# Folded queries: fp32 matmuls replaced by three fp32r passes on split operands

## The chip, the cores and the metric

One core of one Trainium2 chip. The metric is the device time of a launch in microseconds: 888.79 us before, the median of 3 runs (887.5 to 888.91).

## The reference, cut to what matters

Cross attention of 16 sequences of 56 rows on contexts of 1500 rows, then a block with self attention and a mixture of experts.

```python
def xattn(query, key, value, mask, Wq, Wk, Wv, Wo):       # H = 16, DQK = 64, D = 128
    q = jnp.einsum('...i,hio->...ho', query, Wq)
    k = jnp.einsum('...i,hio->...ho', key, Wk)
    v = jnp.einsum('...i,hio->...ho', value, Wv)
    logits = jnp.einsum('...ihj,...khj->...hik', q, k) / sqrt(56)
    probs = softmax(where(mask, logits, -inf))
    return einsum('...hij,...jhk->...ihk', probs, v).reshape(..., H * 64) @ Wo

x = x + xattn(_layernorm(x), ctx_1024, ctx_1024, mask, Wq, Wk, Wv, Wo)
x = x + ffn(_layernorm(x), ...)    # self attention, router, top 2 of 8 experts
```

## The kernel before

Wq and Wk of each head are multiplied once into a 128x128 matrix (`a_w`), so the scores are `(xn @ a_w[h]) @ ctx.T` and the keys are never projected. `fold_queries` makes the first product, in fp32, for a pair of sequences (120 columns, with a gap of 8) and four heads at a time; ScalarE and VectorE then split the result into a high and a low fp32r part, `q_hi` and `q_lo`. The scores and the values take three fp32r matmuls each: high times high and the two mixed products. A step of TensorE turns a block of one sequence's probabilities (`turn`), makes a chunk of the next sequence's scores (`score`) and weighs values (`weigh`); 24 such steps make a sequence, of which the last three have no scores. In every second sequence the folds of a later pair stand in these (`FOLD_AT`), those of the first pair in the opening. The normal rows are transposed into PSUM in the opening and copied out by VectorE (`xnT`).

Of the kernel before, what the change touches and what calls it, by code (L numbers as in the profile page):

```python
# [5 lines left out]
ALU = mybir.AluOpType  # L6
ACT = mybir.ActivationFunctionType
AX_X = mybir.AxisListType.X
F32 = mybir.dt.float32
F32R = mybir.dt.float32r  # L10
# [4 lines left out]
B, SQ, D = 16, 56, 128  # L15
SK = 1500
H, DH = 16, 64
# [21 lines left out]
PAIRS = B // 2  # L39
ROW2 = 64  # L40
ROWS = ROW2 + SQ
# [3 lines left out]
SCALE = float(1.0 / SQ ** 0.5)  # L45
LN_EPS = 1e-5
RSQRT_SEED, NEWTON_STEPS = 0x5F3759DF, 3
HEADS_FOLD = 4
# [13 lines left out]
FOLD_ORDER = (3, 0, 1, 2)  # L62
# [26 lines left out]
def xattn_ffn_kernel(nc: bass.Bass, t, out):  # L89

    ctx, cross, folding = ExitStack(), ExitStack(), ExitStack()
    with ctx:
# [3 lines left out]
        def sb(name, shape, dtype=F32):  # L96

            return cross.enter_context(nc.sbuf_tensor(name, shape, dtype))
# [5 lines left out]
        def sem(name):  # L104
            return ctx.enter_context(nc.semaphore(name))
# [32 lines left out]
        att_inv, aoT = kept("att_inv", [D, ROWS]), kept("aoT", [D, ROWS])  # L138


        a_w = sb("a_w", [D, H, D])
        xnT = sb("xnT", [128, PAIRS, D])
        raw_kT = sb("raw_kT", [D, SK])
        raw_mask = [sb(f"raw_mask{i}", [TR, SK], U8) for i in range(RAW_MASKS)]
        bias_rows = [sb(f"bias_rows{i}", [TR, SK], BF16) for i in range(MASKS - 1)]
# [78 lines left out]
        def bank(name):  # L224
            return ctx.enter_context(nc.psum_tensor(name, [128, 512], F32))
# [3 lines left out]
        pT = [bank(f"pT{i}") for i in range(2)]  # L229
        misc = [bank(f"misc{i}") for i in range(2)]  # L230
        banks = scores + outT
# [13 lines left out]
        s_wqk2 = sem("s_wqk2")  # L245
        s_folded = sem("s_folded")
        s_xn = sem("s_xn")
        s_xT, s_xT_used = sem("s_xT"), sem("s_xT_used")
        s_raw_kT, s_raw_v = sem("s_raw_kT"), sem("s_raw_v")
        s_raw_mask = [sem(f"s_raw_mask{i}") for i in range(RAW_MASKS)]  # L250
        s_kT_hi, s_kT_lo, s_v_hi, s_v_lo = sem("s_kT_hi"), sem("s_kT_lo"), sem("s_v_hi"), sem("s_v_lo")
# [144 lines left out]
        def _(pe):  # L396

            def fold_weights(which, g):

                part, rows = g in (1, 2), slice(DH * (g >= 2), DH * (g >= 2) + DH)  # L400
                w1, w2 = (w_vo[:, 0], w_vo[:, 1]) if which else (w_q, w_k)
                if which:
                    pe.wait_ge(s_wvo, 32)
                    pe.wait_ge(s_q_lo, 4)
                    if g >= 2:
                        pe.wait_ge(s_folded, len(banks) + g - 1)
                else:
                    pe.wait_ge((s_wqk, s_wqk2)[part], 32)
                o = misc[g % 2] if which else banks[g]
                for k in range(HEADS_FOLD):  # L410
                    mm = nc.tensor.matmul(o[:, k * D:(k + 1) * D], w1[rows, part, k, :], w2[rows, part, k, :],
                                          start=True, stop=True)
                mm.then_inc(s_fold, 1)

            def fold_queries(pair, k):

                g = FOLD_ORDER[k]
                if k >= 2:
                    pe.wait_ge(s_q_lo, 4 * pair + k - 1)
                elif pair >= 2 and k == 0:  # L420
                    pe.wait_ge(s_rope, 2 * (pair - 1))
                elif pair >= 2:
                    pe.wait_ge(s_twice, pair - 1)
                for i in range(HEADS_FOLD):
                    mm = nc.tensor.matmul(misc[k % 2][:, i * ROWS:(i + 1) * ROWS], a_w[:, HEADS_FOLD * g + i, :],  # L425
                                          xnT[:, pair, 0:ROWS], start=True, stop=True)
                mm.then_inc(s_q, 1)

            def score(b, d):

                i, c, n = d // NCH, d % NCH, CHUNKS * b + d
                q, ks = b % 2, slice(c * CH, c * CH + CH)
                if i == 0:
                    pe.wait_ge(s_kT_lo, NCH * b + c + 1)
                if c == 0 and i % 2 == 0:
                    pe.wait_ge(s_q_lo, 4 * (b // 2) + min(i // 2 + 2, 4))
                if n >= 2:
                    pe.wait_ge(s_masked, n - 1)
                o = scores[n % 2][0:TR, 0:CH]
                nc.tensor.matmul(o, q_hi[q][:, i, :], kT_hi[:, ks], start=True, stop=False)  # L440
                nc.tensor.matmul(o, q_lo[q][:, i, :], kT_hi[:, ks], start=False, stop=False)  # L441
                nc.tensor.matmul(o, q_hi[q][:, i, :], kT_lo[:, ks], start=False, stop=True).then_inc(s_scores, 1)  # L442
# [299 lines left out]
            for i in range(PAIRS):  # L742
                pe.wait_ge(s_xn, i + 1)
                mm = nc.tensor.transpose(pT[i // 4][:, (i % 4) * D:(i % 4) * D + D], xn[:, i, :], ident[:])
                if i % 4 == 3:
                    mm.then_inc(s_xT, 1)

            pe.wait_ge(s_folded, len(banks))
            pe.wait_ge(s_xT_used, 2)
            for k in range(2):  # L750
                fold_queries(0, k)
            for d in range(CHUNKS):
                score(0, d)
                if d in QUERIES_AT:
                    fold_queries(0, QUERIES_AT[d])
                if d in WEIGHTS_FOLD_AT:
                    fold_weights(1, WEIGHTS_FOLD_AT.index(d))
# [22 lines left out]
        def _(act):  # L780

            def take_weights(which, g):

                act.wait_ge(s_fold, len(banks) + g + 1 if which else FOLD_ORDER.index(g) + 1)
                rows = slice(HEADS_FOLD * g, HEADS_FOLD * (g + 1))
                if which:
                    nc.scalar.copy(b_w[:, rows, :], misc[g % 2][:]).then_inc(s_folded, 1)
                else:
                    nc.scalar.activation(a_w[:, rows, :], banks[g][:], ACT.Copy, scale=-SCALE).then_inc(s_folded, 1)

            def split_keys(b, c):

                if c == 0:
                    act.wait_ge(s_raw_kT, 16 * (b + 1))
                if b:
                    act.wait_ge(s_scores, CHUNKS * b - NCH + c + 1)
                ks = slice(c * CH, (c + 1) * CH)
                nc.scalar.copy(kT_hi[:, ks], raw_kT[:, ks]).then_inc(s_kT_hi, 1)

            def split_values(b, c):  # L800
                if c == 0:
                    act.wait_ge(s_raw_v, 16 * (b + 1))
                if b:
                    act.wait_ge(s_pv, UNITS * b - NT + V_TILES * (c + 1))
                vs = slice(c * VP, (c + 1) * VP)
                nc.scalar.copy(v_hi[:, vs], raw_v[:, vs]).then_inc(s_v_hi, 1)  # L806

            def take_queries(pair, k):

                act.wait_ge(s_q, 4 * pair + k + 1)  # L810
                for two in range(2):
                    for part, (o, folded) in enumerate(query_parts(q_hi[two], pair, k, two)):
                        ins = nc.scalar.copy(o, folded)
                ins.then_inc(s_q_hi, 1)
# [201 lines left out]

            for g in FOLD_ORDER:
                take_weights(0, g)
            for c in range(NCH):
                split_keys(0, c)  # L1020
            for k in range(2):
                take_queries(0, k)
                split_values(0, k)
# [33 lines left out]
        def _(dve):  # L1057
# [38 lines left out]
                nc.vector.tensor_scalar(xn[:, i, :], x_rows[:, i, :], moments[:, i, 0:1], nrm[:, 1, i:i + 1],  # L1096
                                        ALU.subtract, ALU.mult).then_inc(s_xn, 1)

            for half in range(2):
                dve.wait_ge(s_xT, half + 1)  # L1100
                nc.vector.tensor_copy(xnT[:, 4 * half:4 * half + 4, :], pT[half][:]).then_inc(s_xT_used, 1)

            def split_first_keys(b, c):

                dve.wait_ge(s_kT_hi, NCH * b + c + 1)
                ks = slice(c * CH, (c + 1) * CH)
                nc.vector.tensor_tensor(kT_lo[:, ks], raw_kT[:, ks], kT_hi[:, ks], ALU.subtract) \
                    .then_inc(s_kT_lo, 1)

            for c in range(NCH):  # L1110
                split_first_keys(0, c)

            def split_queries(pair, k):

                dve.wait_ge(s_q_hi, 4 * pair + k + 1)
                for two in range(2):
                    for (o, folded), (high, _) in zip(query_parts(q_lo[two], pair, k, two),
                                                      query_parts(q_hi[two], pair, k, two)):
                        ins = nc.vector.tensor_tensor(o, folded, high, ALU.subtract)  # L1119
                ins.then_inc(s_q_lo, 1)  # L1120
# [90 lines left out]
            def largest(c):  # L1211

                _, odds, _, _, _, _ = routing(c)
                dve.wait_ge(s_logits, c + 1)
                then(nc.vector.tensor_reduce(gate_sum[0:ROWS], odds, AX_X, ALU.max))
                nc.vector.tensor_tensor(odds, odds, gate_sum[0:ROWS].unsqueeze(2).to_broadcast(R), ALU.subtract) \
                    .then_inc(s_lmax, 1)
# [555 lines left out]
```

## Time and profile before

| what | value |
|---|---|
| time, median of 3 runs | 888.79 us (887.5 to 888.91) |
| the profiled execution | 887.06 us, span 884.9 us |
| TensorE (PE) busy | 854.5 us, 97% of the span |
| its weight loads (PEld) | 740.9 us, 84% |
| VectorE (DVE) busy | 613.3 us, 69% |
| ScalarE (ACT) busy | 561.3 us, 63% |
| GpSimd (POOL) busy | 572.4 us, 65% |
| mean granted TensorE clock | 0.997 |

A matmul in fp32 leaves two records of MATMUL and two of LDWEIGHTS in the trace, one in fp32r leaves one of each. The records overlap, since the engine is pipelined, so the sum of their durations is more than the time that they take together. Ends of matmuls are modelled.

### The profile page before, as it was taken

How to read it: one execution, taken by the hardware profiler on the slowest of the kernel's cores; microseconds unless marked ns; L12 is line 12 of the kernel's file. 1: busy time of each engine (PE TensorE's matmuls, PEld its weight loads, DVE VectorE, ACT ScalarE, POOL GpSimd, SP SyncE). 2: the span in 40 equal slices, each digit the busy share in tenths (PEclk: the TensorE clock that was granted, in tenths of full speed). 3: DMA queues.
4: the chain of work that ended last, by engine and by line, in shares of the span. 5: the costliest groups of instructions: out<-in, count | busy, mean ns of one | idle time of the engine just before them, and what ended most of it. 6: DMA issues, size and time to landing. Idle time of an engine off the chain costs nothing.

```text
span 884.9 us, 15572 instructions
## 1 busy us (share of the span) xinstructions
PE 854.5 (97%) x5384; PEld 740.9 (84%) x5384; DVE 613.3 (69%) x1722; ACT 561.3 (63%) x1095; POOL 572.4 (65%) x517
## 2 busy tenths in 40 slices
PE   4989999999999999999999999999999999999997
PEld 4679888988898888888898889888988887878896
DVE  5677766667676767776777667767777677578554
ACT  3467674757576666656676667665767576675753
POOL 3666766875687477757675767576857665356654
PEclk9999999999999999999999999999999999999999
DMA  7241213121312121222222212221220121300000
GB/s 238 73 139 33 84 50 104 33 92 36 95 38 82 50 79 53 65 68 64 69 62 72 62 62 65 67 63 61 66 74 23 49 102 50 125 1 1 0 11 11
DMA packets 26695, 56.90 MB, mean 64 GB/s; under 512 B 3458, under 2 KB 20650, under 8 KB 26618
## 3 DMA queue, kind: packets, MB, share of 16 engines
q1 hardware_dynamic: 26618, 55.91, 20.3%
q8 instruction: 43, 0.70, 0.3%
q14 instruction: 34, 0.28, 0.1%
HBM read 55.44 MB, written 0.46 MB: 63 GB/s over the span
## 4 chain that ended last, share of the span: by engine, by line
PE 88%; DVE 3%; issue 3%; ACT 3%; DMA 1%; POOL 1%; SPq 1%; ACTq 0%; DVEq 0%; POOLq 0%
PE pT L453 17%; PE outT L468 8%; PE scores L440 8%; PE outT L470 8%; PE outT L469 8%; PE scores L442 8%; PE scores L441 8%; PE misc L425 3%; PE misc L480 3%; PE pT L697 1%; DMA raw_v<-in_ctx 1%; PE scores L673 1%; PE pT L698 1%; PE pT L699 1%; PE scores L675 1%
## 5 line engine op out<-in xcount | busy, mean ns | idle before, releaser
L1152 DVE TENSOR_TENSOR p_lo<-pT,p_hi 125x512 fp32r<-125x512 f32 (+1 forms) x384 | 238.3, 621 | 183.6 <-ACT p_hi L830 181.3
L830 ACT CAST p_hi<-pT 125x512 fp32r<-125x512 f32 (+1 forms) x384 | 203.4, 534 | 226.7 <-PE pT L453 225.9
L1561 POOL TENSOR_SCALAR p_rows<-p_rows,inv 128x1500 f32<-128x1500 f32 x112 | 171.3, 1531 | 175.1 <-DVE inv L1147 173.3
L1134 DVE CUSTOM_DVE_ANT_0 p_rows<-scores,bias_rows 128x500 f32<-128x500 f32 x336 | 224.7, 669 | 8.4 <-PE scores L442 8.3
L453 PEld LDWEIGHTS pT<-ident,p_rows 128*125 128x125 f32 x1344 | 193.9, 187 | 33.3 <-DVE p_lo L1152 13.8
L453 PE MATMUL pT<-ident,p_rows 128*125 128x128 f32 x1344 | 215.6, 277 | 5.3 <-DVE p_lo L1152 5.0
L821 ACT ACTIVATE p_rows<-p_rows,min_all 128x1500 f32<-128x1500 f32 x112 | 174.1, 1554 | 17.5 <-DVE min_all L1142 17.4
L1554 POOL TENSOR_SCALAR bias_rows<-raw_mask 128x1500 bf16<-128x1500 uint8 x112 | 161.5, 1442 | 21.6 <-DVE xn L1096 12.3
L440 PE MATMUL scores<-kT_hi,q_hi 128*128 128x500 f32 x336 | 158.7, 472 | 6.0 <-DVE q_lo L1119 2.8
L468 PE MATMUL outT<-p_hi,v_hi 125*128 125x512 f32 (+1 forms) x384 | 147.1, 383 | 0.1
L470 PE MATMUL outT<-p_hi,v_lo 125*128 125x512 f32 (+1 forms) x384 | 140.6, 366 | 0.0
L469 PE MATMUL outT<-p_lo,v_hi 125*128 125x512 f32 (+1 forms) x384 | 140.2, 365 | 0.0
L442 PE MATMUL scores<-kT_lo,q_hi 128*128 128x500 f32 x336 | 131.2, 391 | 0.0
L441 PE MATMUL scores<-kT_hi,q_lo 128*128 128x500 f32 x336 | 131.0, 390 | 0.0
L1679 POOL TENSOR_TENSOR act_lo<-act_f,act_hi 128x448 fp32r<-128x448 f32 x56 | 65.9, 1180 | 56.1 <-ACT act_hi L996 56.1
L469 PEld LDWEIGHTS outT<-p_lo,v_hi 125*128 125x128 f32 x384 | 73.3, 191 | 12.1
L468 PEld LDWEIGHTS outT<-p_hi,v_hi 125*128 125x128 f32 x384 | 72.3, 188 | 12.5 <-DVE p_lo L1152 0.4
L470 PEld LDWEIGHTS outT<-p_hi,v_lo 125*128 125x128 f32 x384 | 72.1, 188 | 8.3
L442 PEld LDWEIGHTS scores<-kT_lo,q_hi 128*128 128x128 f32 x336 | 63.4, 189 | 12.8
L1540 POOL TENSOR_TENSOR v_lo<-raw_v,v_hi 125x384 fp32r<-125x384 f32 x64 | 64.7, 1013 | 12.2 <-ACT v_hi L806 9.9
L440 PEld LDWEIGHTS scores<-kT_hi,q_hi 128*128 128x128 f32 x336 | 63.8, 190 | 9.7 <-issue 4.5
L441 PEld LDWEIGHTS scores<-kT_hi,q_lo 128*128 128x128 f32 x336 | 64.7, 192 | 0.3
(216 smaller groups left out, 1160.2 us busy)
## 6 DMA issues: line engine op xcount, KB each, us to landing
raw_mask<-in_mask SPq DMA_DIRECT2D x112, 187.5 KB, 2.4
raw_kT<-in_ctxT SPq DMA_DIRECT2D x16, 750.0 KB, 4.2
raw_v<-in_ctx SPq DMA_DIRECT2D x16, 750.0 KB
up_raw<-in_w_up SPq DMA_DIRECT2D x4, 896.0 KB, 4.9
down_raw<-in_w_down SPq DMA_DIRECT2D x4, 448.0 KB, 5.6
w_q<-in_wqT SPq DMA_DIRECT2D x2, 256.0 KB, 4.7
w_k<-in_wkT SPq DMA_DIRECT2D x2, 256.0 KB, 5.3
w_vo<-in_wvT SPq DMA_DIRECT2D x1, 512.0 KB, 4.6
```

Of the source, the lines that this page charges most:

```text
L440: nc.tensor.matmul(o, q_hi[q][:, i, :], kT_hi[:, ks], start=True, stop=False)
L441: nc.tensor.matmul(o, q_lo[q][:, i, :], kT_hi[:, ks], start=False, stop=False)
L442: nc.tensor.matmul(o, q_hi[q][:, i, :], kT_lo[:, ks], start=False, stop=True).then_inc(s_scores, 1)
L453: mm = nc.tensor.transpose(pT[n % 2][0:KT, i * TR:(i + 1) * TR], p_rows[slot][:, j * KT:(j + 1) * KT], ident[:])
L468: nc.tensor.matmul(o, v_hi[:, vs], p_hi[w][:, 0:cols], start=(j == 0), stop=False)
L469: nc.tensor.matmul(o, v_hi[:, vs], p_lo[w][:, 0:cols], start=False, stop=False)
L470: nc.tensor.matmul(o, v_lo[:, vs], p_hi[w][:, 0:cols], start=False, stop=(j == NT - 1)).then_inc(s_pv, 1)
L821: nc.scalar.activation(p[:], p[:], ACT.Exp, scale=-1.0, bias=min_all[:, n:n + 1], accum_out=den[:, n:n + 1]).then_inc(s_exp, 1)
L830: nc.scalar.copy(p_hi[n % NP][:, 0:cols], pT[n % 2][0:KT, 0:cols]).then_inc(s_p_hi, 1)
L1134: nc.vector.tensor_tensor_reduce(out=p_rows[n % SLOTS][:, c * CH:(c + 1) * CH], in0=scores[g % 2][0:TR, 0:CH], in1=bias_rows[n % MASKS][:, ...
L1152: nc.vector.tensor_tensor(p_lo[n % NP][:, 0:cols], pT[n % 2][0:KT, 0:cols], p_hi[n % NP][:, 0:cols], ALU.subtract).then_inc(s_p_lo, 1)
L1561: nc.gpsimd.tensor_scalar(p[:], p[:], inv[:, n:n + 1], 1.0, ALU.mult, ALU.mult).then_inc(s_p, 1)
```

## The change

The folded weights and the normal rows are kept as a high and a low fp32r part. ScalarE takes the high parts from PSUM, and VectorE subtracts them from what is still there to get the low ones. Each fold is three fp32r matmuls into the same columns of PSUM. The first two folds wait for the low weights and for the first half of the rows, the first score for the second half. The scratch memory reserved for descriptors is set to 8192 bytes.

```diff
-        a_w = sb("a_w", [D, H, D])
-        xnT = sb("xnT", [128, PAIRS, D])
+        a_hi, a_lo = sb("a_hi", [D, H, D], F32R), sb("a_lo", [D, H, D], F32R)
+        xnT_hi, xnT_lo = sb("xnT_hi", [128, PAIRS, D], F32R), sb("xnT_lo", [128, PAIRS, D], F32R)
...
                 for i in range(HEADS_FOLD):
-                    mm = nc.tensor.matmul(misc[k % 2][:, i * ROWS:(i + 1) * ROWS], a_w[:, HEADS_FOLD * g + i, :],
-                                          xnT[:, pair, 0:ROWS], start=True, stop=True)
+                    o, h = misc[k % 2][:, i * ROWS:(i + 1) * ROWS], HEADS_FOLD * g + i
+                    nc.tensor.matmul(o, a_hi[:, h, :], xnT_hi[:, pair, 0:ROWS], start=True, stop=False)
+                    nc.tensor.matmul(o, a_hi[:, h, :], xnT_lo[:, pair, 0:ROWS], start=False, stop=False)
+                    mm = nc.tensor.matmul(o, a_lo[:, h, :], xnT_hi[:, pair, 0:ROWS], start=False, stop=True)
                 mm.then_inc(s_q, 1)
...
-            pe.wait_ge(s_folded, len(banks))
-            pe.wait_ge(s_xT_used, 2)
+            pe.wait_ge(s_a_lo, len(banks))
+            pe.wait_ge(s_xT_used, 1)
             for k in range(2):
                 fold_queries(0, k)
+            pe.wait_ge(s_xT_used, 2)
...
-                    nc.scalar.activation(a_w[:, rows, :], banks[g][:], ACT.Copy, scale=-SCALE).then_inc(s_folded, 1)
+                    nc.scalar.activation(a_hi[:, rows, :], banks[g][:], ACT.Copy, scale=-SCALE).then_inc(s_folded, 1)
+
+            def take_rows(half):
+
+                act.wait_ge(s_xT, half + 1)
+                nc.scalar.copy(xnT_hi[:, 4 * half:4 * half + 4, :], pT[half][:]).then_inc(s_xT_hi, 1)
...
             for g in FOLD_ORDER:
                 take_weights(0, g)
+            take_rows(0)
             for c in range(NCH):
                 split_keys(0, c)
+            take_rows(1)
...
-            for half in range(2):
-                dve.wait_ge(s_xT, half + 1)
-                nc.vector.tensor_copy(xnT[:, 4 * half:4 * half + 4, :], pT[half][:]).then_inc(s_xT_used, 1)
+            for k, g in enumerate(FOLD_ORDER):
+                dve.wait_ge(s_folded, k + 1)
+                rows = slice(HEADS_FOLD * g, HEADS_FOLD * (g + 1))
+                nc.vector.scalar_tensor_tensor(out=a_lo[:, rows, :], in0=banks[g][:].rearrange("p (h n) -> p h n", n=D),
+                                               scalar=-SCALE, in1=a_hi[:, rows, :], op0=ALU.mult, op1=ALU.subtract) \
+                    .then_inc(s_a_lo, 1)
+
+            def low_rows(half):
+
+                dve.wait_ge(s_xT_hi, half + 1)
+                nc.vector.tensor_tensor(xnT_lo[:, 4 * half:4 * half + 4, :], pT[half][:].rearrange("p (t n) -> p t n", n=D),
+                                        xnT_hi[:, 4 * half:4 * half + 4, :], ALU.subtract).then_inc(s_xT_used, 1)
+
+            low_rows(0)
...
             for c in range(NCH):
                 split_first_keys(0, c)
+            low_rows(1)
...
-    nc = bacc.Bacc("TRN2", target_bir_lowering=False, num_devices=1)
+    nc = bacc.Bacc("TRN2", target_bir_lowering=False, num_devices=1, dynamic_dma_scratch_size=8192)
```

## Rows read from the trace of the kernel before

**Rows 1.** The chain's engines, and busy time by stretch.

```profile
PE 88%; DVE 3%; issue 3%; ACT 3%; DMA 1%; POOL 1%; SPq 1%; ACTq 0%; DVEq 0%; POOLq 0%
...
174.00:179.00 5.00, 5.00 (x38) 4.54 (x37) 3.64 (x13) 4.54 (x12) 3.49 (x4) 1.00 0.47 154
```

**Rows 2.** Timeline: start, us, engine, line; then the router's records by tile.

```profile
174.90 0.97 PEld L425 LDWEIGHTS misc<-xnT,a_w 128*128 128x128 f32 x8 [0.33 <-DVE q_lo L1119]
...
176.75 1.05 PE L425 MATMUL misc<-xnT,a_w 128*128 128x120 f32 x8
...
L628 PEld LDWEIGHTS scores<-router,hT x8: 182/185/186, 736.7 to 737.6; 128*120 128x120 f32 x8
L628 PE MATMUL scores<-router,hT x8: 172/249/250, 736.9 to 737.6; 128*120 128x8 f32 x8
```

**Rows 3.** Weight loads by line and form: busy us, mean ns | idle before.

```profile
L441 PEld LDWEIGHTS scores<-kT_hi,q_lo 128*128 128x128 f32 x336 | 64.7, 192 | 0.3
...
L425 PEld LDWEIGHTS misc<-xnT,a_w 128*128 128x128 f32 x256 | 32.2, 195 | 3.8 <-DVE q_lo L1119 2.4 <-issue 1.2
```

**Rows 4.** Timeline of the opening, VectorE and the first score.

```profile
21.05 0.69 DVE L1119 TENSOR_TENSOR q_lo<-misc,q_hi 128x224 fp32r<-128x224 f32 x2 [0.48 <-ACT q_hi L813]
...
21.89 0.46 PE L440 MATMUL scores<-kT_hi,q_hi 128*128 128x500 f32 x1 [2.83 <-DVE q_lo L1119]
```

More of the change, by code:

```diff
@@ L247, in xattn_ffn_kernel @@
         s_xn = sem("s_xn")
-        s_xT, s_xT_used = sem("s_xT"), sem("s_xT_used")
+        s_xT, s_xT_hi, s_xT_used = sem("s_xT"), sem("s_xT_hi"), sem("s_xT_used")
+        s_a_lo = sem("s_a_lo")
         s_raw_kT, s_raw_v = sem("s_raw_kT"), sem("s_raw_v")
```

## The prediction

> TensorE bounds the kernel where the change acts: 97% of the span is its busy time, 88% of the chain that ended last is its work, and it is busy for all 5.00 us of the stretch from 174 to 179 us, in which a pair's queries are folded [rows 1].
>
> The change removes half of the work by columns: a product in fp32 is two records, each of which passes 120 columns twice, and three fp32r records pass them once each. What counts is how fast records follow each other. Four heads are eight records in 1.05 us, some 0.11 us each once the pipeline's end is taken off [rows 2]. The router's records have 8 columns instead of 120, and still start about 0.1 us apart (eight from 736.9 to 737.6), with weight loads of 185 ns [rows 2]. So the weight load, not the columns, sets the pace of short records, and the fp32r loads of the score matmuls last just as long (192 ns against 195 for the fold) [rows 3]. Twelve records then take 12 x 0.11 = 1.32 us instead of 0.89, 0.43 more per four heads. Seven pairs fold in the steady part: 28 x 0.43 = 12 us, on the path. The wait of 0.33 us before the third fold of a pair is filled by it (2.4 us over seven) [rows 2]: 10 us remain.
>
> In the opening VectorE gets four low parts of the weights (0.69 us each, an estimate from the row of q_lo), most of them while it waits; the low rows of the second half stand ahead of q_lo, which releases the first score [rows 4]. I count 0.7 us of delay. The longer folds there lie behind VectorE's chain.
>
> The strongest way to the other side: fp32r loads overlap better than fp32 ones and a record takes its 50 ns of columns and some 20 ns more; twelve are then 0.84 us, the steady part gains 28 x 0.05 = 1.4 us, and with the opening the kernel ends at about 888 us, or 887 if the wait goes too.
>
> I predict 899.0 us, with 893.5 to 903.0 as the range; faster by over 0.2% 0.09, within 0.2% 0.05, slower by over 0.2% 0.86.

## The result and the profile after

The kernel got slower: 902.64 us (902.33 to 902.95, 4 runs) against 888.15 us (4 runs) on the same chip, a ratio of 1.0166 with an interval of 1.0154 to 1.0178, or 14.5 us more. The forecast was 899.0 us.

From the page of the kernel after, the span, the busy time of the engines and the chain (before: 884.9 us, PE 854.5, PEld 740.9, and [rows 1]):

```profile
span 900.8 us, 15834 instructions
...
PE 871.5 (97%) x5512; PEld 759.3 (84%) x5512; DVE 616.2 (68%) x1726; ACT 563.6 (63%) x1097; POOL 573.5 (64%) x517
...
PE 89%; DVE 4%; issue 3%; ACT 3%; POOL 1%; DMA 1%; SPq 0%; ACTq 0%; DVEq 0%; POOLq 0%
```

TensorE has 128 records more (three for each of 128 products instead of two) and is busy for 17.0 us longer; the other engines gain 1 to 3 us each. The chain is TensorE's as before.

A fold is one call of `fold_queries`, four heads of one pair of sequences; each of the eight pairs has four folds. The fold by tile (least, median and most ns), first the matmul of the kernel before and then the first of the three passes after; [rows 3] has the weight load before:

```profile
L425 PE MATMUL misc<-xnT,a_w x256: 264/275/422, 17.0 to 632.4; 128*128 128x120 f32 x128
...
L427 PEld LDWEIGHTS misc<-xnT_hi,a_hi x128: 187/192/333, 16.9 to 645.8; 128*128 128x128 f32 x128
L427 PE MATMUL misc<-xnT_hi,a_hi x128: 217/274/440, 17.0 to 645.9; 128*128 128x120 f32 x128
```

One fp32r record lasts as long as one fp32 record did, 274 ns against 275, and its weight load lasts 192 ns, against a mean of 195. The timeline of the kernel after, in the folds of a pair in the steady part (start, us, engine, line):

```profile
269.25 0.22 PE L427 MATMUL misc<-xnT_hi,a_hi 128*128 128x120 f32 x1
269.31 0.28 PE L428 MATMUL misc<-xnT_lo,a_hi 128*128 128x120 f32 x1
269.42 0.27 PE L429 MATMUL misc<-xnT_hi,a_lo 128*128 128x120 f32 x1
269.53 0.27 PE L427 MATMUL misc<-xnT_hi,a_hi 128*128 128x120 f32 x1
269.64 0.27 PE L428 MATMUL misc<-xnT_lo,a_hi 128*128 128x120 f32 x1
269.75 0.28 PE L429 MATMUL misc<-xnT_hi,a_lo 128*128 128x120 f32 x1
```

Records follow each other every 0.11 us, so one head costs 0.33 us. Before, a head had two records at the same distance, 0.22 us.

Comparing the two traces at the same instructions gives where the time went. "Period" is the distance from one pair's folds to the next, from the second steady pair to the last: (639.19 - 176.76) / 5 = 92.49 us after, (627.00 - 172.07) / 5 = 90.99 us before.

| stretch | before, us | after, us | lag gained, us |
|---|---|---|---|
| first steady fold starts | 86.33 | 89.52 | 3.2 |
| seven pairs, 1.5 us each: period | 90.99 | 92.49 | 10.5 |
| a matmul between the routers' two halves starts | 779.52 | 793.65 | 0.4 |
| a matmul ten microseconds later | 789.32 | 804.58 | 1.1 |
| last transposes start | 880.59 | 895.87 | 0.0 |
| end of the span | 884.9 | 900.8 | 0.6 |

The 0.4 and 1.1 us belong to one stretch in which TensorE ran at 1.2 instead of 2.4 GHz. Busy time and granted clock (PEclk) there, in the kernel after:

```profile
787.10:791.10 4.00, 2.80 (x15) 1.73 (x13) 3.59 (x4) 3.62 (x6) 4.00 (x3) 1.00 0.00 0
791.10:795.10 4.00, 3.59 (x17) 2.65 (x18) 2.39 (x3) 0.15 (x2) 1.44 (x2) 0.71 0.02 4
```

The engine had been idle for 1.61 us just before. The kernel before shows no such stretch here, after an idle time of 1.56 us at the same place; it has one in its opening, from 22.9 to 25.9 us (granted clock 0.50). A kernel with all folds back in fp32 (the fourth experiment, 888.0 us) has it here, too, as the same view of that kernel shows:

```profile
778.60:781.60 3.00, 3.00 (x15) 1.67 (x13) 0.62 (x1) 1.00 (x2) 0.96 (x1) 0.50 0.00 0
```

So this 1.5 us does not need the extra records and is not counted as their cost. The two traced executions are 15.9 us apart and the medians 14.5; that of the kernel before took 887.06 us, 1.1 us less than its median.

### The profile page after: what moved, and what is told of

It is laid out like the page before. It is cut to its first block, busy times and chain, and to the rows that moved or that the text cites. A ratio compares the mean times of both kernels' runs of the same rounds, so it can differ in the third digit from the quotient of the medians.

```text
span 900.8 us, 15834 instructions
## 1 busy us (share of the span) xinstructions
PE 871.5 (97%) x5512; PEld 759.3 (84%) x5512; DVE 616.2 (68%) x1726; ACT 563.6 (63%) x1097; POOL 573.5 (64%) x517
## 4 chain that ended last, share of the span: by engine, by line
PE 89%; DVE 4%; issue 3%; ACT 3%; POOL 1%; DMA 1%; SPq 0%; ACTq 0%; DVEq 0%; POOLq 0%
PE pT L456 17%; PE scores L443 8%; PE outT L471 8%; PE outT L473 8%; PE outT L472 8%; PE scores L445 8%; PE scores L444 8%; PE misc L483 3%; PE misc L428 2%; PE misc L429 2%; PE misc L427 2%; PE pT L700 1%; PE scores L676 1%; PE pT L701 1%; PE pT L702 1%
```

## The experiments

All edits are to the kernel after, in the fold. Periods are measured as above.

### Half of the columns in two of three passes

```diff
-                    nc.tensor.matmul(o, a_hi[:, h, :], xnT_hi[:, pair, 0:ROWS], start=True, stop=False)
-                    nc.tensor.matmul(o, a_hi[:, h, :], xnT_lo[:, pair, 0:ROWS], start=False, stop=False)
-                    mm = nc.tensor.matmul(o, a_lo[:, h, :], xnT_hi[:, pair, 0:ROWS], start=False, stop=True)
+                    part = misc[k % 2][:, i * ROWS:i * ROWS + ROWS // 2]
+                    nc.tensor.matmul(part, a_hi[:, h, :], xnT_lo[:, pair, 0:ROWS // 2], start=True, stop=True)
+                    nc.tensor.matmul(part, a_lo[:, h, :], xnT_hi[:, pair, 0:ROWS // 2], start=True, stop=True)
+                    mm = nc.tensor.matmul(o, a_hi[:, h, :], xnT_hi[:, pair, 0:ROWS], start=True, stop=True)
```

> Two of the three fp32r passes of each fold stream 60 columns instead of 120, with the full 128 weight columns; the third is whole. This leaves the low-part products out of the queries (and their second half of columns). Theory, the weight load sets the pace of short records: records keep following each other every 0.111 us, four heads still take about 1.33 us, and the kernel stays at 902.6 us (901.5 to 903.5). Rival A, the columns set it (an fp32r pass of few columns needs two cycles for each, 120 columns = 0.1 us): two records of three fall to about 0.055 us, four heads to 0.89 us, 28 folds give back 12 us, less the 2.3 us that the wait for q_lo takes again, and the kernel comes to about 892 us. Rival B, a fixed time for each record: as the theory, 902.6 us.

Measured: 902.03 us (900.42 to 904.03), ratio to before 1.016 (1.0144 to 1.0176); the period is 92.48 us. The timeline of this kernel:

```profile
270.68 0.25 PE L428 MATMUL misc<-xnT_lo,a_hi 128*128 128x60 f32 x1
270.76 0.28 PE L429 MATMUL misc<-xnT_hi,a_lo 128*128 128x60 f32 x1
270.87 0.30 PE L430 MATMUL misc<-xnT_hi,a_hi 128*128 128x120 f32 x1
271.01 0.25 PE L428 MATMUL misc<-xnT_lo,a_hi 128*128 128x60 f32 x1
```

The three records of a head still take 0.33 us (270.68 to 271.01), and the four folds of a pair still span 7.20 us. A third of the streamed columns was taken away and nothing came back: the columns do not set the pace. Rival A falls. The order of the three passes changed with this edit, too, and the time did not.

### Half of the weight columns in two of three passes

```diff
-                    nc.tensor.matmul(o, a_hi[:, h, :], xnT_hi[:, pair, 0:ROWS], start=True, stop=False)
-                    nc.tensor.matmul(o, a_hi[:, h, :], xnT_lo[:, pair, 0:ROWS], start=False, stop=False)
-                    mm = nc.tensor.matmul(o, a_lo[:, h, :], xnT_hi[:, pair, 0:ROWS], start=False, stop=True)
+                    part = misc[k % 2][0:D // 2, i * ROWS:(i + 1) * ROWS]
+                    nc.tensor.matmul(part, a_hi[:, h, 0:D // 2], xnT_lo[:, pair, 0:ROWS], start=True, stop=True)
+                    nc.tensor.matmul(part, a_lo[:, h, 0:D // 2], xnT_hi[:, pair, 0:ROWS], start=True, stop=True)
+                    mm = nc.tensor.matmul(o, a_hi[:, h, :], xnT_hi[:, pair, 0:ROWS], start=True, stop=True)
```

> Two of the three fp32r passes of each fold load 64 weight columns instead of 128 and stream all 120 columns; the third is whole. This leaves the low-part products out of the queries. Theory, the weight load sets the pace: these two records fall to what 120 columns need, 0.05 to 0.07 us, four heads from 1.33 to about 0.95 us, 28 folds give back about 10 us, and the kernel comes to 891 to 894 us. Rival A, the columns set the pace: unchanged, 902.6 us. Rival B, a fixed time for each record: unchanged, 902.6 us.

Measured: 889.91 us (888.98 to 890.45, 10 runs), ratio 1.002 (1.0011 to 1.003); the period is 91.06 us. The timeline, and below it the weight loads of this kernel by tile:

```profile
264.56 0.22 PE L428 MATMUL misc<-xnT_lo,a_hi 128*64 128x120 f32 x1
264.62 0.22 PE L429 MATMUL misc<-xnT_hi,a_lo 128*64 128x120 f32 x1
264.67 0.28 PE L430 MATMUL misc<-xnT_hi,a_hi 128*128 128x120 f32 x1
264.78 0.22 PE L428 MATMUL misc<-xnT_lo,a_hi 128*64 128x120 f32 x1
```

```profile
L428 PEld LDWEIGHTS misc<-xnT_lo,a_hi x128: 133/139/228, 16.4 to 633.9; 128*64 128x64 f32 x128
...
L430 PEld LDWEIGHTS misc<-xnT_hi,a_hi x128: 187/192/334, 16.6 to 634.0; 128*128 128x128 f32 x128
```

With 64 weight columns a record is followed 0.06 us later, with 128 it is 0.11 us, at the same 120 streamed columns and the same number of records. A head takes 0.22 us (264.56 to 264.78), as with two fp32 records. Halving the stream gave nothing and halving the load gave back 12.7 us, so the load sets the pace, and a fixed time per record (rival B) falls too. The time is 1 us under the range that was expected, as the opening, too, gave time back: the first score starts at 22.01 instead of 23.82 us.

### The same twelve records in bf16

```diff
-        a_hi, a_lo = sb("a_hi", [D, H, D], F32R), sb("a_lo", [D, H, D], F32R)
-        xnT_hi, xnT_lo = sb("xnT_hi", [128, PAIRS, D], F32R), sb("xnT_lo", [128, PAIRS, D], F32R)
+        a_hi, a_lo = sb("a_hi", [D, H, D], BF16), sb("a_lo", [D, H, D], BF16)
+        xnT_hi, xnT_lo = sb("xnT_hi", [128, PAIRS, D], BF16), sb("xnT_lo", [128, PAIRS, D], BF16)
```

> The high and low parts of weights and rows are kept in bf16, so the same twelve records for four heads are bf16 ones (the queries are less exact). The only bf16 weight load in the traces lasts 127 ns against 188 to 195 ns for fp32 and fp32r. Theory, the weight load sets the pace, and a four-byte load needs about twice the cycles of a two-byte one: records follow each other every 0.06 to 0.07 us, four heads take about 0.8 us, less than the 0.89 us of two fp32 records for each head, and the kernel comes to 886 to 891 us, near or below the kernel before. Rival A, fp32r streams few columns at half rate: bf16 does not, so it gives the same time as the theory, and this run does not tell it from the theory. Rival B, a fixed time for each record: unchanged, 902.6 us.

Measured: 885.0 us (883.48 to 889.74), ratio 0.9973 (0.9954 to 0.9992); the period is 90.48 us. By tile, the first pass:

```profile
L427 PEld LDWEIGHTS misc<-xnT_hi,a_hi x128: 94/98/149, 17.2 to 629.9; 128*128 128x128 bf16 x128
L427 PE MATMUL misc<-xnT_hi,a_hi x128: 215/217/322, 17.2 to 629.9; 128*128 128x120 bf16 x128
```

The load falls from 192 to 98 ns, and in the timeline twelve records follow each other every 0.053 us. That is close to what 120 columns would take at the rate of this kernel's records of 384 columns, which are 0.174 us apart in the median (an estimate of 0.054). Three passes are then cheaper than two fp32 records. The total came 1 us under the expected range. Not all of the gain is kept, since part of it turns into a wait: TensorE now reaches the third fold before the first is split, as the timeline shows:

```profile
265.98 0.23 PE L427 MATMUL misc<-xnT_hi,a_hi 128*128 128x120 bf16 x1 [0.48 <-DVE q_lo L1142]
```

### The splitting kept, one fp32 matmul of the high parts

```diff
-                    nc.tensor.matmul(o, a_hi[:, h, :], xnT_hi[:, pair, 0:ROWS], start=True, stop=False)
-                    nc.tensor.matmul(o, a_hi[:, h, :], xnT_lo[:, pair, 0:ROWS], start=False, stop=False)
-                    mm = nc.tensor.matmul(o, a_lo[:, h, :], xnT_hi[:, pair, 0:ROWS], start=False, stop=True)
+                    mm = nc.tensor.matmul(o, a_hi[:, h, :].bitcast(F32), xnT_hi[:, pair, 0:ROWS].bitcast(F32),
+                                          start=True, stop=True)
```

> The splitting of weights and rows stays as it is, with all its work on ScalarE and VectorE, but each fold is one fp32 matmul of the high parts (two records, as before the change) instead of three fp32r ones; the products with the low parts are left out. Theory, the number of records is the cost and the splitting only delays the opening: the distance from one pair's folds to the next is again 90.97 us, the first score comes 0.5 to 1 us later than in the kernel before (21.89 us), and the kernel takes 888.5 to 890 us, unless TensorE's clock in the opening goes another way, which the traces price at up to 2.6 us more. Rival C, the splitting or the new places in memory slow the steady part: the distance between folds stays near 92.5 us and the kernel near 900 us.

Measured: 888.0 us (887.59 to 890.41, 10 runs), ratio 1.0003 (0.9994 to 1.0013); the period is 90.97 us. The opening in the timeline:

```profile
16.73 3.74 PE L427 MATMUL misc<-xnT_hi,a_hi 128*128 128x120 f32 x16 [1.05 <-DVE xnT_lo L1119]
...
19.52 0.68 DVE L1119 TENSOR_TENSOR xnT_lo<-pT,xnT_hi 128x512 fp32r<-128x512 f32 x1
...
21.14 0.69 DVE L1141 TENSOR_TENSOR q_lo<-misc,q_hi 128x224 fp32r<-128x224 f32 x2 [0.22 <-ACT q_hi L821]
...
21.97 0.46 PE L442 MATMUL scores<-kT_hi,q_hi 128*128 128x500 f32 x1 [1.50 <-DVE q_lo L1141]
```

All the splitting, the new tiles, the new waits and the smaller scratch memory together cost nothing that can be measured (at most 1.2 us by the interval); rival C falls. The first score starts at 21.97 us, 0.08 us later than in [rows 4], and not the 0.5 to 1 us later that was expected.

### The first pair's folds in fp32, the other seven pairs as after

```diff
+                    if pair == 0:
+                        mm = nc.tensor.matmul(o, a_hi[:, h, :].bitcast(F32), xnT_hi[:, pair, 0:ROWS].bitcast(F32),
+                                              start=True, stop=True)
+                        continue
...
```

> The kernel after, but with the four folds of the first pair, in the opening, as one fp32 matmul of the high parts each (its products with low parts are left out); the other seven pairs keep three fp32r passes. Theory: what the change costs beyond the 10.5 us of 28 folds in the steady part is mostly the opening, where 24 records at half rate (0.21 us each, 5.34 us) stand ahead of the first score. The distance between the folds of one pair and the next stays 92.5 us, the first score comes at about 22.0 us instead of 23.82, and the kernel takes 899 to 900.5 us. Rival: the opening's delay comes from the clock alone, whatever its records are, so the kernel stays within 0.7 us of 902.6.

Measured: 898.77 us (898.15 to 899.99), against 887.79 us for the kernel before on that chip, ratio 1.0121 (1.0086 to 1.0155); the period is 92.48 us. The timeline of its opening:

```profile
16.48 3.57 PE L428 MATMUL misc<-xnT_hi,a_hi 128*128 128x120 f32 x16 [0.96 <-DVE xnT_lo L1124]
21.55 0.46 PE L447 MATMUL scores<-kT_hi,q_hi 128*128 128x500 f32 x1 [1.50 <-DVE q_lo L1146]
```

The steady part keeps its 1.5 us for each pair. Against the kernel before on its own chip 11.0 us of the 14.5 are left, so 3.5 us come back; between the two medians, taken on two chips, it is 3.9 us (902.64 to 898.77). The interval of the 11.0 is wide, 7.6 to 13.8 us. The first score is 2.3 us earlier than in the kernel after and the first steady fold 4.6 us (84.87 instead of 89.52). The rival, a delay whatever the records are, falls. But the clock changed with the records: in this trace the loads of the first scores last 0.19 us, in that of the kernel after 0.33 us until 28.1 us.

## Why the prediction was right about the direction, and short in the opening

The main cause of the 14.5 us is that a short fp32r matmul on TensorE costs its weight load and not its columns, and the change makes three loads where there were two: 0.33 us instead of 0.22 for each head. In the steady part that is 10.5 of the 14.5 us; the rest came in the opening.

- **Weight loads, not columns.** The prediction said that records with few columns follow each other every 0.11 us because of the load of 128 weight columns, fp32 or fp32r. This held. (It also called the change half of the work by columns; by its own count, two records of twice 120 columns against three of once 120, it is a quarter. Nothing rested on that.) After the change they do so every 0.11 us, and four heads are twelve such records instead of eight. With 60 instead of 120 columns in two of the three passes the kernel took 902.03 us, no less than the 902.64 of the change. With 64 instead of 128 weight columns in the same two passes it took 889.91 us, and those records came 0.06 us apart. With the operands in bf16 the load lasted 98 ns instead of 192, the records came 0.053 us apart, and the kernel took 885.0 us.
- **The load by rule.** The Trainium skill, page "TensorE: Matmul & The Clock Gate", section "LDWEIGHTS (loading the stationary operand)", puts a load at the number of weight columns divided by 1.2, in ns. By that rule 128 columns are an estimated 107 ns and 64 are 53 ns. The distances between records agree at the full clock: 111 ns and 58 ns. The load records themselves are longer, 192 and 139 ns, and overlap. At half clock the records of 128 columns came 0.21 us apart, twice the rule's figure, so here the rule held at the full clock alone.
- **Why bf16 escapes.** The Trainium skill, same page, section "Weight-path perf modes — Fast Weight Load (FWL) and DoubleRow", says that the compiler turns on a faster load for 128 weights when the type is not FP32. The bf16 run agrees, with its load at half the duration; the fp32r loads of 192 ns are no faster than the fp32 ones. No run here turned that mode on or off by itself.
- **The steady part.** The prediction had 12 us for 28 folds, less 2.4 us for the wait before the third fold of a pair, about 10 us in all. Measured: 1.5 us for each of seven pairs, 10.5 us. TensorE is busy throughout those folds, so nothing hid it. The wait did go, as forecast: the kernel before has idle time of 0.33 us there and the kernel after none.
- **The opening: the step that failed.** The prediction charged 0.7 us to the splitting on VectorE and nothing to the longer folds, which it took to lie behind VectorE's work. It was the other way round. With all the splitting kept and the fp32 matmuls put back the kernel took 888.0 us, as the kernel before did: the splitting is free, within the 1.2 us of the interval. With only the first pair's folds put back to fp32 it took 898.77 us: the extra records of that pair, with the clock that came with them, cost 3.5 us measured against the kernel before on the same chip, or 3.9 us between the medians. The term put at 0.7 us was five times as large and had another cause.
- **Why they cost so much there.** TensorE ran the first folds at half rate, which is 1.2 GHz: the 24 records ahead of the first score took 5.34 us, 0.21 us apart, with loads of 333 ns. (The level is read from these durations, as the column of the granted clock says 1.00 there.) The 16 of the kernel before took 2.02 us at 2.4 GHz. ScalarE's split waits for them, VectorE's for ScalarE, and the first score for both, as the timeline of the kernel after shows:

```profile
22.35 0.59 ACT L822 CAST q_hi<-misc 128x224 fp32r<-128x224 f32 x2 [1.43 <-PE misc L429]
...
22.98 0.69 DVE L1142 TENSOR_TENSOR q_lo<-misc,q_hi 128x224 fp32r<-128x224 f32 x2 [1.61 <-ACT q_hi L822]
...
23.82 0.76 PE L443 MATMUL scores<-kT_hi,q_hi 128*128 128x500 f32 x1 [1.50 <-DVE q_lo L1142]
```

- **What the clock did after the first score.** VectorE waited 1.61 us there, so the chain ran through the folds and not through VectorE's own work. The first scores ran at half rate, too, until about 28.1 us, as weight loads of the kernel after show (the first two lines); with the first pair's folds in fp32 they ran at the full clock (the last line). In the kernel before, half rate stood from 22.9 to about 26 us.

```profile
23.95 0.34 PEld L444 LDWEIGHTS scores<-kT_hi,q_lo 128*128 128x128 f32 x1
28.28 0.19 PEld L428 LDWEIGHTS misc<-xnT_lo,a_hi 128*128 128x128 f32 x1
...
21.63 0.19 PEld L448 LDWEIGHTS scores<-kT_hi,q_lo 128*128 128x128 f32 x1
```

- Against the kernel before, the first score came 1.9 us late (23.82 instead of 21.89 us) and the first steady fold 3.2 us.
- **The rival of a smaller cost.** It was that fp32r loads would overlap better and a record would take some 70 ns; it would have ended near 888 us, or 887 with the wait gone, though 888 less 2.4 us is under 886. At the full clock three loads of 128 fp32r weight columns in a row took 0.33 us, 0.11 each.
- **The sum.** 10.5 us in the steady part and 3.5 to 3.9 us in the opening make 14.0 to 14.4 of the measured 14.5 us. How the opening's part divides between the extra records and the clock at which they and the first scores ran was not separated, and why half rate lasted longer is open: the kernel with fp32 in the first pair ran its first 16 records mostly at half rate too (3.57 us), and then had the full clock for its first scores.
- **The forecast.** It was 899.0 us, the 888.79 of the kernel before with 12, less 2.4, and 0.7 us. The measured 902.64 us lies 0.4 us inside the top of its range of 893.5 to 903.0. That the range held although the opening was missed is in part luck: the steady part, where the mechanism was right, is nearly three quarters of the change.

## What to carry to other kernels

Before trading one fp32 matmul for three fp32r passes, compare streamed columns with weight columns. In this kernel, at 120 columns, each record costs its load of 128 weight columns (0.11 us), fp32 needs two loads for a product and three passes need three. The stream has to outlast the load, as it does in this kernel's records of 384 to 512 columns, whose distances (0.17 to 0.23 us) follow the columns. In a fold like this one, fewer weight loads (888.0 us), narrower stationary tiles (889.91 us) or a two-byte type (885.0 us, with less exact queries) help; fewer streamed columns do not (902.03 us). Work added in the opening has a price of its own: here TensorE ran it at half rate while ScalarE, VectorE and the first score waited for it.

## What the runs showed of the hardware

- Single distances can differ where the sum does not: in a row of two fp32r records of 60 columns and one of 120, the distances were 0.08, 0.11 and 0.14 us, and their sum was the 0.33 us of three loads. The sum is what counted for the time.
- The granted clock of the profile's stretches can read 1.00 where the records show half rate. From 17 to 22 us of the kernel after, the PEclk column says 1.00, while the weight loads of the folds there last 333 ns instead of 192:

```profile
17.00:22.00 5.00, 5.00 (x24) 5.00 (x24) 3.88 (x8) 2.24 (x8) 1.76 (x2) 1.00 0.99 346
```

- In an opening the durations of the records are the safer sign of the clock.
